# Loads of a tree's weights issued in pairs with a wait after each, and a result stored from two queues

**Profile.** One profiled execution on the slowest core, in us unless ns is written; L12 is line 12 of the kernel. 1 busy time (PEld: TensorE's weight loads), 2 busy tenths in 40 slices (PEclk: granted clock), 3 DMA queues, 4 the chain that ended last, 5 costly groups with the idle time before them and its releaser, 6 DMA issues.

```text
span 133.1 us, 5539 instructions; the slowest of 8 cores (131.1 to 133.1 us)
## 1 busy us (share of the span) xinstructions
PE 112.6 (85%) x2252; PEld 88.5 (66%) x2252; DVE 95.1 (71%) x304; ACT 45.8 (34%) x172; POOL 57.9 (44%) x181
## 2 busy tenths in 40 slices
PE   5949988909899998888996499999999999999930
PEld 1416836709799987888996385567776777877720
DVE  0569476991478879886786979898399669937660
ACT  2556234805466564555561112350320032010000
POOL 7160039889910008000202776000499548846820
PEclk9999999985699999999999955999999999999997
DMA  3894479999800000000000000000000000000002
GB/s 19 195 255 144 123 135 231 228 238 246 161 15 22 5 5 5 9 4 10 12 11 14 0 0 0 0 5 0 5 0 0 5 0 0 5 5 7 0 0 67
DMA packets 9046, 7.28 MB, mean 55 GB/s; under 512 B 4122, under 2 KB 7610, under 8 KB 9018
## 3 DMA queue, kind: packets, MB, share of 16 engines
q1 hardware_dynamic: 8620, 6.89, 23.6%
q10 hardware_dynamic: 398, 0.01, 0.2%
HBM read 6.59 MB, written 0.20 MB: 51 GB/s over the span
## 4 chain that ended last, share of the span: by engine, by line
PE 58%; DVE 17%; issue 7%; POOL 6%; DMA 5%; ACT 4%; SPq 1%; DVEq 0%; POOLq 0%; ACTq 0%
PE pairs L1292 56%; DMA early<-x_dram 5%; DVE h_lo L780 2%; DVE w_f L992 1%; DVE weighed L1006 1%; ACT h_hi L1206 1%; DVE xt L884 1%; DVE xt L877 1%; POOL summed L679 1%; DVE xb L979 1%; POOL summed L675 1%; DVE x_p L712 1%; POOL rs L581 1%; ACT x1s L1195 1%; POOL ys L682 1%
## 5 line engine op out<-in xcount | busy, mean ns | idle before, releaser
L1292 PE MATMUL pairs<-h_hi,w_hi 128*128 128x49 f16 x492 | 35.2, 189 | 0.6 <-ACT h_hi L1206 0.6
L1206 ACT ACTIVATE h_hi<-pairs 128x98 f16<-128x98 f32 x82 | 20.5, 257 | 23.2 <-PE pairs L1292 22.3
L1292 PE MATMUL pairs<-h_hi,w_lo 128*128 128x49 f16 x324 | 26.3, 184 | 1.4 <-issue 1.4
L1292 PEld LDWEIGHTS pairs<-h_hi,w_hi 128*128 128x128 f16 x492 | 26.4, 100 | 1.4 <-ACT h_hi L1206 0.8
L1292 PE MATMUL pairs<-h_lo,w_hi 128*128 128x49 f16 x324 | 23.7, 185 | 1.3 <-DVE h_lo L780 0.7
L780 DVE TENSOR_TENSOR h_lo<-h_f,h_hi 128x98 f16<-128x98 f32 x52 | 14.2, 274 | 10.4 <-ACT h_f L1208 9.1
L1292 PEld LDWEIGHTS pairs<-h_hi,w_lo 128*128 128x128 f16 x324 | 18.8, 96 | 1.8 <-issue 1.7
L1292 PEld LDWEIGHTS pairs<-h_lo,w_hi 128*128 128x128 f16 x324 | 17.9, 96 | 2.2 <-DVE h_lo L780 1.0
L1292 PE MATMUL pairs<-w_p,w_f 128*128 x144 | 19.0, 286 | 0.0
L1292 PEld LDWEIGHTS pairs<-w_p,w_f 128*128 128x128 f16 x144 | 12.7, 97 | 4.8
L1006 DVE TENSOR_TENSOR weighed<-pairs,coef 128x384 f32<-128x384 f32 x18 | 9.5, 549 | 8.7 <-POOL coef L438 6.8
(11 more groups left out here) (214 smaller groups left out, 248.5 us busy)
## 6 DMA issues: line engine op xcount, KB each, us to landing
w_f<-w_dram SPq DMA_DIRECT2D x4, 512.0 KB, 9.8
w_f<-w_dram SPq DMA_DIRECT2D x4, 256.0 KB, 11.7
early<-taps_dram SPq DMA_DIRECT2D x2, 256.0 KB, 6.4
early<-weights_dram SPq DMA_DIRECT2D x1, 512.0 KB, 7.6
w_f<-w_dram SPq DMA_DIRECT2D x4, 128.0 KB, 10.1
early<-weights_dram SPq DMA_DIRECT2D x1, 384.0 KB, 7.2
w2t_f<-w_top_dram SPq DMA_DIRECT2D x2, 192.0 KB, 3.8
w_f<-w_dram SPq DMA_DIRECT2D x6, 64.0 KB, 4.2
```

The source lines that it names most:

```text
L1206: a.activation(h_hi[l][:, :, to:to + SEG], z, ACT.Tanh, scale=1 / WSCALE).then_inc(hi_ready, 1)
L1292: return mm(z, w, x, start=start, stop=True, skip_group_check=True)
```

**Old kernel.**

| | us |
|---|---|
| median of 3 runs | 136.88 |
| lowest and highest | 134.58, 137.82 |
| the profiled execution's own time | 134.91 |
| its span (slowest core; the cores: 131.1 to 133.1) | 133.1 |
| TensorE matmul busy | 112.6 (85%) |
| VectorE busy | 95.1 (71%) |
| GpSimd busy | 57.9 (44%) |
| ScalarE busy | 45.8 (34%) |

**Task.**

```python
h = conv(x, cos(phases) * w_real - sin(phases) * w_imag)      # (8, 735, 64), 16 taps
n = layernorm(h)
for l in range(2):                                            # 256 hidden units
    n = scan(lambda s, p: tanh(p + s @ W_hh[l].T), n @ W_ih[l].T + b[l])
h = h + n @ fc_w.T + fc_b
t, node, y = layernorm(h), 0, 0                               # per token
for level in range(8):
    score = t @ w1s[node] + b1s[node]
    y = y + gelu(abs(score)) * (t @ w2s[node] + b2s[node])
    node = 2 * node + 1 + (score > 0)
out = h + y
```

**Change tried.** Behind each pair of loads of the tree's weights (one block: two loads, one for each half of the partitions), SyncE waits until both have landed, for eight of the nine blocks. The result is computed as five tiles and one, not three and three, and stored by two transfers: the first by SyncE, the second by ScalarE's queue. `COLUMNS_OF` keeps the old three ranges for the places that used them for something else.

```diff
-STORES = ((0, HALF), (HALF, TILES - HALF - 1), (TILES - 1, 1))
+STORES = ((0, TILES - 1), (TILES - 1, 1))
+COLUMNS_OF = ((0, HALF), (HALF, TILES - HALF - 1), (TILES - 1, 1))
@@ SyncE
             for level in (5, 4, 3, 2):
                 for sib in range(2):
                     load_w2(level, sib)
+                    sp.wait_ge(s_w2load[level, sib], 32)
@@ SyncE, end
-            for part, (first, n) in enumerate(STORES):
-                if part < 2:
-                    sp.wait_ge(s["out_ready"], part + 1)
-                to = TILE_AT[first]
-                sp.dma_start(out[:, to:to + n, :], y_out[:, first:first + n, :]).then_inc(s_stored, 16)
+            first, n = STORES[0]
+            sp.wait_ge(s["out_ready"], 1)
+            sp.dma_start(out[:, TILE_AT[first]:TILE_AT[first] + n, :], y_out[:, first:first + n, :]).then_inc(s_stored, 16)
             sp.wait_ge(s_stored, 16 * len(STORES))
@@ VectorE, outputs
-                for half in range(2):
-                    tiles = slice(half * HALF, (half + 1) * HALF)
+                for first, n in STORES:
+                    tiles = slice(first, first + n)
                     v.tensor_tensor(y_out[:, tiles, :], ...
@@ ScalarE, behind gathering(ends[0])
+            first, n = STORES[1]
+            act.wait_ge(ends[0]["out_ready"], 2)
+            act.dma_start(out[:, TILE_AT[first]:TILE_AT[first] + n, :], y_out[:, first:first + n, :]).then_inc(s_stored, 16)
```

More of the change, by code:

```diff
@@ L771, in columns_of_inputs @@
                 dve.wait_ge(s_xT, 2 * half + 1)
-                for first, n in STORES[half:2 * half + 1]:
+                for first, n in COLUMNS_OF[half:2 * half + 1]:
                     to, at = TILE_AT[first] * P, first % HALF * P
@@ L1280, in _ @@
                 for part, (first, n) in enumerate(STORES):
-                    if part < 2:
-                        act.wait_ge(ends[1]["out_ready"], part + 1)
+                    act.wait_ge(ends[1]["out_ready"], part + 1)
                     to = TILE_AT[first]
```

**Predicted.** The prediction took the bound to be SyncE's ordered queue, delaying the biases and so `rs` on the chain of waits. Terms: 4.9 + 1.5 - 1.1, about +5.3 us, giving 142.3 us, range 138 to 148 us.

**Outcome.** Run time went up by 9.2%.

| | before | after |
|---|---|---|
| median of four runs each, us | 136.12 | 147.87 |
| lowest and highest | 134.58, 137.82 | 146.76, 149.6 |
| the profiled execution's own time, and its span | 134.91, 133.1 | 148.58, 146.9 |
| spans of the cores 0, 2, 4, 6 | 131.1, 132.8, 132.8, 132.6 | 138.3, 139.1, 141.3, 138.4 |
| spans of the cores 1, 3, 5, 7 | 132.7, 132.3, 133.1, 132.2 | 146.9, 142.0, 146.8, 142.7 |

The ratio is 1.0916, with a 95% interval of 1.0776 to 1.1057: slower. Some executions of any of these kernels run in a slower state, and every ratio and interval here is of the fast ones alone, so it can differ a little from the ratio of the medians, which are of all.

The account below looks back on a forecast made before the run.

Parts of the forecast that it names:

- The main cause: On SyncE's single ordered queue, the bias loads wait behind the sixteen tree loads; their delay puts 4.9 us on the path.
- The free time ahead of `rs`: GpSimd stands 11.32 us before its first `rs`, so the bias loads may come 11.3 us later for nothing.
- The delay of the biases: Tree loads on SyncE's queue take 36 us instead of 19.1, so biases come 16 us late, 4.9 us on the path.
- The low clock behind the long wait of TensorE: TensorE, standing long near 60 us, may fall to the low clock for a while: about 1.5 us.
- The store by two queues: At the final store, three issues of 2.20 us become one on each of two queues; the last starts about 1.1 us sooner.
- VectorE's own waits for tree weights: VectorE's waits for blocks of tree weights should not bind, as the pieces are spread to 68 us; no cost counted.
- The gap of TensorE near 27 us: TensorE's 3.26 us gap at 26.82 us may be instructions late behind deep load queues; that gain would be lost later.

**Why the prediction had the right sign and half the size.**

The forecast was 142.3 us, 5.4 us above the median of before as it stood then (136.88 us); measured was 147.87 us, 11.75 us above the 136.12 us of all runs of before. The measured change is over twice the forecast one. That the time still lies inside the stated range of 138 to 148 us, by 0.13 us, is luck.

**The main cause, which the forecast named: the waits delay the small bias loads that stand behind the tree's loads in SyncE's single order.** GpSimd waits for all biases before it computes `rs`, VectorE waits for `rs`, and TensorE for VectorE's `h_lo`. With the tree loads and the old store left alone and only the bias loads held back to 55 to 59 us, the kernel took 147.53 us against 135.8 us (ratio 1.085). With all waits kept and the bias loads issued between the pairs, it took 134.91 us (ratio 0.986). So the waits cost everything by way of the biases and nothing by way of the tree's weights.

**The free time ahead of `rs`, forecast as 11.3 us that a delay may take for nothing: right.** On core 5 the biases came 24.2 us late and `rs` 12.5 us late; 11.3 us of the difference were GpSimd's free time, the rest a slightly quicker preparation. With the waits behind the first two blocks only, the bias loads started 5 to 9 us late and the kernel took 134.92 us against 135.8 us, so nothing was lost below that margin.

**The delay of the biases, forecast as 16 us: this is the step that failed.** It was 24.2 us on core 5 and 23.6 us on core 1. Because 11.3 us are free, a miss of 8 us on 16 us became 12.5 us instead of 4.9 us on the path: the error of a term is passed on whole, while the term itself is reduced by the margin. The forecast took 36 us for the eight rounds of two loads and a wait: 17 us of data at 228 to 246 GB/s, the rate of the kernel before with all its loads queued, and 2.4 us more for each round. The trace has 38 us (cores 0 and 3) to 42 us (cores 4 and 5). By the forecast's terms a round of 1 MB takes 6.8 us. On core 1 the two took 8.5 and 8.6 us. The first shared the DMA engines with 384 KB of other weights issued just ahead of it: 1.37 MB moved from 15 to 22 us, 196 GB/s. Then nothing moved from about 22.8 to 26.0 us, and the second pair's data took 5.1 us and its landing 1.0 us more. So that round had 3.5 us without its data moving, where the forecast had 2.4 us, and 5.1 us of data, where it had 4.4 us. On core 5 the last four rounds, of 256 and 128 KB, took 4.0 to 4.3 us each, where the forecast's terms give 3.5 and 3.0 us. The idle time was thus sized too small, and the rate of a deep queue too high for a queue that fills and empties. The other side of it was measured too: with each wait one block later, so that a pair is always queued, the time from the first tree load to the last two took 25 to 27.5 us by core, and the kernel 134.04 us against 135.4 us (ratio 0.987). The rest of the 8 us is a start of the tree loads 0.9 us later and a bias phase 1.6 us longer on core 5.

The Trainium skill, page "DMA: Bandwidth & Descriptors", section "Anatomy of one DMA — SWDGE (gpsimd) path", gives a fixed part of about 2.0 us for each transfer, most of it the wait until the last byte is confirmed. It is told there for transfers issued from GpSimd; these came from SyncE. The rounds of the smallest loads, 128 KB in all, took 3.0 and 3.7 us on core 1, of which the first issue is 0.57 us, so 2.4 to 3.1 us from the second issue to the landing, with the data's own time in it. That is near the page's figure.

**The low clock behind the long wait of TensorE, forecast as 1.5 us: near, as far as it can be told.** TensorE stood 15 us and then worked six more at half clock on core 1. From `rs` to the end of the span it took 67.9 us before and 70.7 us after on core 1, 68.4 and 69.5 us on core 5, and 0.3 us less to 1.5 us more on the other six. No run took the clock apart from the rest of that stretch.

**The store by two queues, forecast as 1.1 us less: wrong.** With the new store alone the kernel took 136.05 us against 135.8 us (ratio 1.0021, 0.9977 to 1.0064). The 1.1 us took the 2.20 us of the three old issues as a row of equal parts. On core 5 the third had in truth begun 0.9 us after the first and was itself the long one, so the store on ScalarE's queue began only 0.6 us sooner behind `y_out`; and it landed in 2.9 to 3.4 us by core, where the 32 KB took 2.5 to 2.9 us on SyncE's queue. The forecast counted the issue and left the landing as it was.

**VectorE's own waits for tree weights, forecast as nothing: right but for a trifle.** The longest on any core was 1.8 us, once, near 30 us.

**The gap of TensorE near 27 us: in part as suspected.** Before, TensorE stood 3.26 us there on core 5 and waited for nothing that the profile shows. The forecast held that this might come from the deep load queues and that any gain would be lost in the later wait. The longest gap between 22 and 37 us was 2.5 to 3.3 us on the eight cores before, 2.7 to 3.7 us with the new store alone, and 0 to 1.7 us after the change. The waits are all that the last two differ in, so the waits shorten it. VectorE then reached its wait for `rs` early: it waited 15.5 us for an `rs` that came 11.4 us later than before on core 1. In the three kernels that keep waits and have the biases in time (or 0.4 us late, on two cores of one), a gain of 1.0 to 1.4% remained. That it comes from the gap is likely and not isolated by a run. With each wait one block later, the gap stayed on four cores of the profiled execution (2.8 to 3.5 us) and they spanned 131.0 to 133.1 us; on the four others it was 0.7 to 2.1 us, and they spanned 128.5 to 130.2 us. Behind the gap the clock falls as well: on core 5 before it was 0.50 from 30 to 34 us, and on core 7 of that execution, with a gap of 1.0 us, 1.00. What TensorE waits for in the gap isn't shown; the page of the profile counts loads of kind "instruction" on queues of their own, but no run took those apart.

**What to carry to other kernels.**

A wait put into a queue that issues loads for several consumers delays all that is behind it in that order, and the price is found at the last consumer of the last small load, less the time that it has free. Put the small urgent loads ahead of the wait or between the load and its wait, and keep one transfer queued while you wait for another, or the DMA engines stand idle in every round. When an estimate is about to be reduced by a margin, bound it from above as well, as its error passes the margin undiminished.

**What the runs showed of the hardware.**

- A store of 32 KB took 2.9 to 3.4 us by core from issue to landing on ScalarE's queue, with a store of 160 KB beside it on SyncE's; as the last of three on SyncE's queue it had taken 2.5 to 2.9 us. What of the difference is the queue, and what the other store, stays open.
- The odd cores issued small loads more slowly, in both kernels: three bias loads from `biases_dram` took 1.36 to 1.37 us on cores 1, 3, 5 and 7 and 0.98 to 0.99 us on cores 0, 2, 4 and 6. From the first bias load to the end of the last issue it took 13.8 us on core 1 and 11.4 us on core 0 after the change. While the issue is off the critical path nobody sees it (spans of 131.1 to 133.1 us); once it is on it, the odd cores set the time, with 142.0 to 146.9 us against 138.3 to 141.3 us. Not all of that is the issue: the bias loads also began later on some cores than on others (53.3 to 58.3 us).
- Two loads of 512 KB with nothing else queued, the second round of the change, took 7.2 to 8.6 us by core from the first issue to the landing, 122 to 145 GB/s, where the kernel before, with its loads all queued, moved 228 to 246 GB/s.
